# Softmax sums of a causal self-attention by two products with ones for each head

**Profile.** The page is one execution under the profiler, slowest core; times in us unless marked ns, Lnnn a source line. Parts: engine busy times, 40 slices in busy tenths (PEclk is TensorE's granted clock), DMA queues, the critical chain, the costliest instruction groups (busy, mean ns, idle before and its releaser), DMA issues. The chain is left out here.

```text
span 2629.1 us, 52642 instructions
## 1 busy us (share of the span) xinstructions
PE 1984.2 (75%) x17186; PEld 1291.4 (49%) x17188; DVE 1703.0 (65%) x4347; ACT 944.7 (36%) x1963; POOL 997.9 (38%) x1735
## 2 busy tenths in 40 slices
PE   3898867759998677777757898887777222599966
PEld 1555544446665344444446566676544111367742
DVE  2667647664444565566523799745677799578769
ACT  0343423332221344444434444441133344355521
POOL 3443421010000377777854344463210355344410
PEclk8999978859998798999979799998888555599969
DMA  4000000000000010001000000000000000000000
GB/s 128 2 0 0 1 1 1 0 1 0 0 0 29 2 27 18 18 18 26 20 18 1 12 1 0 1 0 32 1 1 0 1 0 0 1 1 0 1 5 28
DMA packets 23691, 25.95 MB, mean 10 GB/s; under 512 B 4704, under 2 KB 19488, under 8 KB 23456
## 3 DMA queue, kind: packets, MB, share of 16 engines
q1 hardware_dynamic: 23584, 24.58, 3.7%
HBM read 13.04 MB, written 2.10 MB: 6 GB/s over the span
## 5 line engine op out<-in xcount | busy, mean ns | idle before, releaser
L987 DVE TENSOR_REDUCE negmax<-bank 128x2 f32<-128x512 f32 x256 | 164.3, 685 | 98.8 <-PE bank L1214 98.8
L1923 POOL TENSOR_TENSOR E<-E,recips 128x512 f32<-128x512 f32 x128 | 134.0, 1047 | 238.9 <-DVE recips L1882 238.7
L1075 POOL TENSOR_TENSOR prob<-prob 128x256 f32<-128x256 f32 x256 | 180.1, 736 | 0.0
L1135 ACT ACTIVATE prob<-bank 128x512 f32<-128x512 f32 x256 | 132.2, 602 | 118.4 <-PE bank L1237 118.4
L385 POOL TENSOR_SCALAR_AFFINE_SELECT prob<-prob 128x256 f32<-128x256 f32 x256 | 99.9, 409 | 196.6 <-ACT prob L426 196.6
L306 DVE TENSOR_REDUCE negmax<-bank 128x2 f32<-128x512 f32 (+1 forms) x192 | 122.9, 683 | 68.0 <-PE bank L487 68.0
L2066 PE MATMUL bank<-KX,xT 128*128 128x512 f32 x256 | 144.8, 650 | 23.9 <-ACT KX L1977 19.1
L160 POOL TENSOR_SCALAR veps<-mv 128x2 f32<-128x2 f32 x160 | 35.6, 222 | 328.0 <-DVE mv L191 325.5
L426 ACT ACTIVATE prob<-bank 128x384 f32<-128x384 f32 x256 | 106.3, 496 | 124.3 <-PE bank L513 124.3
L1069 POOL TENSOR_SCALAR_AFFINE_SELECT prob<-prob 128x256 f32<-128x256 f32 x256 | 99.2, 414 | 129.6 <-ACT prob L1135 125.6
L162 POOL TENSOR_TENSOR rstd<-veps,minus_half 128x2 f32<-128x2 f32 x192 | 137.3, 715 | 16.0
(11 more groups left out here) (346 smaller groups left out, 5246.1 us busy)
## 6 DMA issues: line engine op xcount, KB each, us to landing
shared<-recips SPq DMA_DIRECT2D x64, 128.0 KB, 3.2
out_x<-X SPq DMA_DIRECT2D x16, 128.0 KB, 1.8
row_tile<-in_rows SPq DMA_DIRECT2D x1, 1792.0 KB, 13.9
weights_first<-in_L_w SPq DMA_DIRECT2D x3, 512.0 KB, 5.7
sums<-Oraw SPq DMA_DIRECT2D x64, 16.0 KB, 1.7
ctxT<-in_ctxT SPq DMA_DIRECT2D x2, 256.0 KB, 9.7
weights_first<-in_L_w SPq DMA_DIRECT2D x2, 256.0 KB, 4.6
weights_second<-in_L_w SPq DMA_DIRECT2D x2, 256.0 KB, 2.9
```

The lines of the kernel that those rows point to most:

```text
L987: dve.tensor_reduce(negmax[:, qt, :].rearrange("p (g j) -> p g j", g=G)[:, g0:g0 + 2, 2 * jp + odd], two_groups(bank), AX_X, ALU.max, nega ...
L1075: pool.tensor_tensor(out=exps[:, 0:T], in0=exps[:, 0:T], in1=exps[:, T:2 * T], op=ALU.add).then_inc(s.summed, 1)
L1135: act.activation(prob[h % (2 * HG)][:, 0:512], SC[h % HG][:, :], ACT.Exp, scale=cfg.scale).then_inc(s.exp_done, 1)
L1923: pool.tensor_tensor(out=by_head(E[u]), in0=by_head(E[u]), in1=recips[u][:, :].unsqueeze(2).to_broadcast([P, HU, TC]), op=ALU.mult).then_i ...
```

**Old kernel.**

| what | before |
|---|---|
| median of 3 runs | 2626.4 us (2625.68 to 2627.86) |
| profiled execution, its own time | 2630.75 us |
| span of its trace | 2629.1 us |
| TensorE (PE) busy | 1984.2 us (75%) |
| VectorE (DVE) busy | 1703.0 us (65%) |
| GpSimd (POOL) busy | 997.9 us (38%) |
| ScalarE (ACT) busy | 944.7 us (36%) |
| additions of key tiles, line 1075 | 180.1 us busy, 256 of 736 ns |

**Computes.**

```python
xn = _ln(x, lnx_g, lnx_b)
yn = _ln(y, lny_g, lny_b)
q = jnp.einsum('bsc,hcd->bhsd', xn, wq)
k = jnp.einsum('btc,hcd->bhtd', yn, wk)
v = jnp.einsum('btc,hcd->bhtd', yn, wv)
a = jax.nn.softmax(jnp.einsum('bhsd,bhtd->bhst', q, k) * D ** (-0.5), axis=-1)
if causal:
    mask = (jnp.arange(t)[None, :] > jnp.arange(s)[:, None]).astype(a.dtype)
    a = a * mask
o = jnp.einsum('bhst,bhtd->bhsd', a, v)
```

**Change tried.** The additions on GpSimd are left out. The products with ones run over both key tiles of each head, two for each head where there was one, and accumulate in PSUM. They wait for the exponentials of the group in place of the additions.

```diff
-            def add_keys(n, h):
-                exps = prob[h % (2 * HG)]
-                pool.wait_ge(s.masked, H * n + h + 1)
-                pool.tensor_tensor(out=exps[:, 0:T], in0=exps[:, 0:T], in1=exps[:, T:2 * T],
-                                   op=ALU.add).then_inc(s.summed, 1)
...
-                    for j in range(HG):
-                        add_keys(n, HG * gr + j)
...
             def denominators(n, gr):
                 bank, first = O[gr % 2], HG * (gr % 2)
-                pe.wait_ge(s.summed, H * n + HG * (gr + 1))
-                for j in range(HG):
-                    last = product(bank, j, slice(T, 2 * T), g.ones[:, 0:SLOT], prob[first + j][:, 0:T], stop=True)
+                pe.wait_ge(s.exp_done, H * n + HG * (gr + 1))
+                for t in range(NT):
+                    for j in range(HG):
+                        last = product(bank, j, slice(T, 2 * T), g.ones[:, 0:SLOT], prob[first + j][:, t * T:(t + 1) * T],
+                                       stop=t == NT - 1)
                 last.then_inc(s.pv_done, 1)
```

More of the change, by code:

```diff
@@ L921, in wide_self_attention @@
         s = sem_space(nc, ctx, name, LN_SEMS + " a_full a_free b_full b_free negmax_ready scores_ready exp_done "
-                      "masked summed pv_done o_free gathered recip_done shared heads_normed v_ready bias_added")
+                      "masked pv_done o_free gathered recip_done shared heads_normed v_ready bias_added")
         sb, two = scratch(nc, ctx)
```

**After the run.** Change in run time: -0.46%.

The median went from 2626.35 us to 2616.79 us (2610.4 to 2623.8, 6 runs): the changed kernel takes 0.9954 of the time of before, 95% interval 0.994 to 0.9968. That is 9.6 us, where 7.4 were predicted. The profiled execution took 2611.0 us, one of the quick ones, and the one profiled before, 2630.75 us, was slower than the six that the first median stands for; what follows is therefore read from single stretches and not from totals. The stage itself, from its first transposes to those of the next stage, went from 515.7 us (843.93 to 1359.60) to 506.3 (841.49 to 1347.83) in the two traces, 9.3 us less. The other 10.8 us between their spans (2629.1 and 2609.0) lie in stages that the change does not touch.

The account below looks back on a forecast made before the run. No engine is busy throughout: TensorE, VectorE and ScalarE hand two PSUM banks to each other; the end is bound by the shared reciprocals' transfer. 2626.4 - 5.3 - 3.5 + 1.6, about 2619 us; 2607 to 2631 with 8 chances in 10.

Parts of the forecast that it names:

- The end of the stage: Last batch: products with ones no longer wait 4.7 us for additions; the shared reciprocals' transfer then binds, saving about 3.5 us.
- rstd comes earlier: Steady state: VectorE's 0.38 us wait for GpSimd's rstd goes, and later work moves up; 14 x 0.38 = 5.3 us saved.
- The products are nearly hidden: TensorE, each head group: added products, about 0.35 us, mostly fall in existing waits; charged 0.1 us a batch, 1.6 us in all.
- The strongest case for the other side: Products not hidden: 0.35 us in 64 groups, 22 us, less 8.8 saved, gives 2640 us; slower by over 0.2%: 0.14.

**Why the prediction was right, and what it missed.**

The main cause of the measured gain of 9.6 us (2626.35 to 2616.79) is that GpSimd no longer has the additions in its queue. With the additions taken away and TensorE's products left single, so that half the keys were missing from the sums, the kernel already took 0.9952 of the time of before, against 0.9954 for the whole change; with the second products put in and the additions kept, it took 1.0019. The prediction named GpSimd's queue, and that held. That its size, 7.4 us, came so near is in part luck: two of its terms were wrong and cancel. In batches at full clock the additions, taken away with the products left single, gave 0.93 us a batch and not 0.38, and the second products, put in after that, took 0.74 back and not 0.1.

- **The end of the stage, 3.5 us.** The prediction said that the last batch would gain about this, because the transfer of shared reciprocals then binds. The mechanism was right: the wait of 4.7 us for the additions is gone, and GpSimd waits 2.3 us for that transfer. The size is not shown as cleanly. The stretch became 3.8 us shorter (80.1 to 76.3), but its granted clock also rose from 0.85 to 0.90; with the additions taken away and single products it became 2.1 us shorter at 0.86.
- **rstd comes earlier, 0.38 us in each of 14 batches.** VectorE waited this long in the batch for rstd, the layer norm's reciprocal root, which stood behind four additions in GpSimd's queue. The wait went. But an earlier rstd was not enough for it: with the additions kept, and the root only moved ahead of the fourth of them, the normalisation behind it (xn) took 1.03 us in place of 0.71, because that addition ran beside it, and the kernel took 0.9999 of before. In the changed kernel the way from the score maxima ahead of xn (the fifth of eight rounds) to xn became 0.27 us shorter, not 0.38, since 0.1 us of that way is there without any wait.
- **The products are nearly hidden, 0.1 us in a batch.** Four heads' second products took 0.43 us, not 0.35, and with the additions kept they cost 0.19 us in a batch at full clock. So hidden they were, by about nine tenths of 4 x 0.43, but the price was nearly twice the 0.1. In the changed kernel, where the additions are gone, it was 0.74 us in a batch (27.98 to 28.72), and most of that by the next point. With four products for each head the batch took 31.36 us in place of 28.72, so there was room for one doubling and no more.
- **What the sum left out: who runs beside whom.** This is the step that failed. The prediction took VectorE's work as fixed. Its first layer norm has two steps, centring and scale, and each runs as a pair of instructions. Before, GpSimd's one addition of residual and bias ran under the scale, which took 1.15 us; the change moved it under the centring, which went from 0.60 to 1.18, while the scale fell to 0.50. The gain of 0.65 and the loss of 0.58 nearly cancelled, and that is the luck in the sum. That this is a cause and not a coincidence was tried in both kernels: moving that single addition behind the last head group took the kernel before to 0.9962 of its time, with all additions still there, and shortened a batch of the changed kernel from 28.72 to 28.21 us.
- **The clock.** The prediction had no term for it. At full clock a batch gained 0.19 us, 2.7 us in 14 batches. In the traced executions the mean batch gained 0.42 us, 5.9 in 14, since four of twelve batches and not ten had a stretch at 1.2 GHz; so 3.2 us of these traces are the clock's, and part of the 3.8 at the end besides. That 5.9 and 3.8 make up the 9.6 proves little: it is one execution of each kernel, and the two also differ by 10.8 us in stages that the change does not touch. The mean granted clock of all executions rose from 0.872 to 0.880. The second products have a part in it: with them and the additions it was 0.876, without both 0.872. But where they came with the additions, the kernel was slower for all its clock, so what the clock is worth by itself was not settled.

The strongest case for the other side, 2640 us by unhidden products, was a real mechanism, one doubling further on: four products for each head took 1.0145 of before.

The Trainium skill, SBUF — State Buffer, section Who interferes with whom, says that a VectorE instruction with two inputs in SBUF contends with a GpSimd instruction that reads SBUF, and that the order of issue decides which of them blocks. The traces agree with the first: the scale took 1.15 us under GpSimd's addition and 0.50 without it. On the order they agree in part: where the addition started 0.37 us after the pair of centring instructions, it was the addition that took longer, 0.83 against 0.74 us; where it started 0.29 us after them, in the changed kernel, the pair took 1.18 us and the addition its 0.74, though the pair's first instruction had started ahead of it.

**What to carry to other kernels.**

When work is taken off an engine that nobody seems to wait for, list what stands behind it in that engine's queue, and look at which instructions of its neighbour each of these then falls upon: here one addition of 0.77 us in a batch, moved, was worth nearly as much as 256 removed (0.9962 and 0.9954 of the time). Compare the durations of VectorE instructions of one kind and size; here two durations (0.60 and 1.15 us in the kernel before) were the sign of a collision, and the cheap cure was to move the other party. Read the steady state from batches at one clock, and count the others apart.

**What the runs showed of the hardware.**

- A VectorE instruction pair of 128 x 128 with two inputs in SBUF took 0.50 us with GpSimd quiet, 0.60 to 0.61 beside GpSimd's small reciprocal root (128 x 2), 1.15 to 1.18 beside a GpSimd addition of 128 x 256, and 0.81 beside GpSimd masks. Subtract-and-multiply with one value for each partition (xn) took 0.70 with only masks beside it and 1.03 beside an addition.
- Four heads' products of 128 x 32 with 256 columns in fp32 cost 0.43 us together, at full clock.
- More products raised the mean granted clock (0.8725 to 0.876 with the additions kept) without making the kernel faster (1.0019).
